# One key tile of four moves to the other row half of TensorE, in an attention stage that shares the array between two streams

## The chip, the cores and the metric

The kernel runs on one core of one Trainium2 chip. The metric is the device time of one launch in microseconds; the kernel before has a median of 4465.57 us over three runs.

## The reference, cut to what matters

The program is one transformer block: layer norm with modulation, attention with a relative bias, and a gated feed-forward whose operands are rounded to FP4 and back. Only the attention stage is touched.

```python
q, k, v = (heads(q_), heads(k_), heads(v_))        # B=4, H=16, L=2048, HD=16
bias = tisa_bias(...)                              # depends on i - j and the head alone
logits = jnp.einsum('bhld,bhmd->bhlm', q, k) * scale + bias[None]
attn = jax.nn.softmax(logits, axis=-1)
out = jnp.einsum('bhlm,bhmd->bhld', attn, v)
```

## The kernel before, in words

An earlier stage writes q, k, v and the bias table to scratch memory; a later one does the feed-forward. Between them the attention stage runs 256 **steps**: 16 heads x 4 batches x 4 chunks of 512 queries. The chunk number inside a group of four steps is called c.

Softmax needs the largest logit of each query row before the exponential. So each step does two streams of work, the first of them two steps ahead of the second (LEAD = 2):

- **Items.** Eight items a step. An item is 128 query rows against half of the keys: two parts of four matmuls each (`max_part`, `p_max<-k_max,q_max`), then one VectorE pass over 1024 columns that adds the bias and takes the maximum (`row_half`, `half_out`). `p_max` has two slots; a semaphore (`s_slot`, or `s_row` for one of the eight) frees a slot for PE.
- **Logits.** Sixteen key tiles of 128 keys a step. A tile is four matmuls of q and k with the row shift (`log_products`, `p_log<-q_log,k_log`) and four of the bias (`log_bias`, `p_log<-bias_win,pick`); then ScalarE takes the exponential (`probs<-p_log`). `p_log` has three banks; the exponential of a tile frees its bank for the tile three entries later (`s_bank`).

The tiles of a step are handled in four groups of four, called **quads** here (j = 0 to 3, tiles n = 0 to 3). In each quad PE also does one group of the product with the values (`p_acc<-probs,v_st`), of the quad two before. It has two **value sets**: `values(0, q)` contracts partitions 0 to 63 and `values(1, q)` partitions 64 to 127, both into the same bank of `p_acc`. A semaphore (`s_pv`) makes each set wait until the one before it is done.

The array is used in tiles of 64 rows by 32 columns. Operands on partitions 0 to 63 use the upper row half, operands on 64 to 127 the lower. Before the change the items and value set 0 are on the upper half (the **item half**), all logits and value set 1 on the lower (the **log half**).

PE's instructions are in the order in which `step` writes them. After quad 1 it also turns the row shifts of the next step (`shift_rows`), and after quad 2 the finished output rows (`out_rows`, four whole-array transposes); each takes one of the three banks. ScalarE copies `p_acc` out after the last tile of quad 1 (`copy_acc`), and the first value set of the next accumulation waits for that copy (`s_acc`). The loop over steps on PE has two steps in its body.

Loads for the logits go out from SyncE's queue (q, k and v) and from GpSimd's (the bias window, the table of sums, and the two shift rows that `store_shift` writes under q). A step starts when its q (`s_qlog`) and its window and shift rows (`s_win`) have landed; the keys of the next group of four steps are loaded in c = 3 and at the start of c = 0.

## Time and profile before

| | |
|---|---|
| three runs | 4465.57, 4467.42, 4437.53 us |
| the profiled execution, its own time | 4481.45 us |
| its span | 4479.7 us |
| mean granted TensorE clock | 0.958 |
| busy, whole span | PE 90%, VectorE 76%, ScalarE 62%, GpSimd 22% |

The span is the time between the first and last instruction that the profile shows; the execution's own time has 1.75 us around it. The attention stage is most of the span. A busy PE in this table means that some matmul was in flight, not that both row halves had work. So the table can't say which half is full; for that one has to look at single instructions, with PE's and ScalarE's side by side.

### The profile page before, as it was taken

Reading aid. Unit: us, or ns where it says so; the run is one execution under the profiler, and the core shown is the slowest. Engines: PE = TensorE matmul, PEld = TensorE weight load, DVE = VectorE, ACT = ScalarE, POOL = GpSimd, SP = SyncE. Lnnn points to the kernel's source line nnn. Section 1 sums busy time; section 2 is a strip of 40 time slices with the busy share of each in tenths; the row PEclk is TensorE's granted clock in tenths of the full one; section 3 lists DMA queues with packets and bytes.
Section 4 is the critical chain, followed back from the end, with each engine's and each line's share of the span. In section 5 each row is a group of like instructions: output and inputs, shape, how many; then the busy total and the mean of one; then the engine's idle time right before and its main releaser. Section 6 shows DMA issues by size and latency. Waiting matters only on the chain. (4 is left out here: it accounts for less than half of the span.)

```text
span 4479.7 us, 174097 instructions
## 1 busy us (share of the span) xinstructions
PE 4036.1 (90%) x69912; PEld 2022.1 (45%) x69912; DVE 3424.8 (76%) x5890; ACT 2755.3 (62%) x5354; POOL 979.2 (22%) x2644
## 2 busy tenths in 40 slices
PE   2397899999999999999999999999999996788888
PEld 1164344444444444444444444444444442455555
DVE  6533777777787877777777877777777775999998
ACT  1154577777777777777777777777777774222222
POOL 0000123222222223232222222232323223000000
PEclk7598899999999999999999999999999998899999
DMA  3244122121212122222212121222222111000000
GB/s 100 61 158 153 41 51 62 46 61 44 61 45 60 47 58 54 51 58 50 60 44 62 44 61 45 59 53 54 56 50 61 45 45 51 9 13 13 13 14 14
DMA packets 391544, 238.25 MB, mean 53 GB/s; under 512 B 275426, under 2 KB 365922, under 8 KB 388962
## 3 DMA queue, kind: packets, MB, share of 16 engines
q0 software_dynamic: 146432, 116.42, 10.4%
q1 hardware_dynamic: 242418, 117.69, 9.7%
q10 hardware_dynamic: 2544, 2.76, 0.2%
q14 instruction: 130, 1.06, 0.1%
q8 instruction: 20, 0.33, 0.0%
HBM read 191.11 MB, written 44.64 MB: 53 GB/s over the span
## 5 line engine op out<-in xcount | busy, mean ns | idle before, releaser
L992 DVE CUSTOM_DVE_ANT_0 half_out<-p_max,sum_tab 128x1024 bf16<-128x1024 f32 x2048 | 2490.0, 1225 | 769.2 <-PE p_max L803 766.2
L969 ACT ACTIVATE probs<-p_log 128x512 f32<-128x512 f32 x4096 | 2223.8, 597 | 796.6 <-PE p_log L824 774.1
L834 PE MATMUL p_acc<-probs,v_st 64*32 64x512 f32 x16384 | 2178.3, 600 | 46.8 <-PEq L792 21.4
L815 PE MATMUL p_log<-q_log,k_log 50*32 50x512 f16 x16384 | 1627.8, 384 | 55.2 <-PEq L792 50.0
L824 PE MATMUL p_log<-bias_win,pick 64*32 64x512 f16 x16384 | 1629.1, 383 | 2.7 <-issue 2.7
L803 PE MATMUL p_max<-k_max,q_max 48*32 48x512 f16 x16384 | 1286.6, 385 | 43.2 <-PEq L792 34.8
L815 PEld LDWEIGHTS p_log<-q_log,k_log 50*32 50x32 f16 x16384 | 494.8, 90 | 874.1 <-issue 729.2
L834 PEld LDWEIGHTS p_acc<-probs,v_st 64*32 64x32 f32 x16384 | 441.0, 105 | 234.1 <-issue 170.7
L803 PEld LDWEIGHTS p_max<-k_max,q_max 48*32 48x32 f16 x16384 | 374.9, 89 | 215.5 <-issue 122.7
L824 PEld LDWEIGHTS p_log<-bias_win,pick 64*32 64x32 f16 x16384 | 425.7, 91 | 91.7 <-issue 23.4
L1047 POOL DMA_DIRECT2D q_log<-shiftT x256 | 163.4, 638 | 1019.5 <-ACT shiftT L960 1013.2
L1307 PE MATMUL p_gu<-wguT,qT 128*128 128x512 f32 (+1 forms) x768 | 322.7, 570 | 0.9 <-DVE src L1250 0.9
L1033 POOL DMA_DIRECT2D bias_win<-g_scr x256 | 179.1, 700 | 243.1 <-PE p_log L824 219.3
L1216 ACT COPY qT<-p_t 128x896 f32<-128x896 f32 x67 | 60.7, 906 | 268.5 <-PE p_t L1299 268.5
L1307 PEld LDWEIGHTS p_gu<-wguT,qT 128*128 128x128 f32 x768 | 142.2, 192 | 156.4 <-issue 126.0
L849 PEld LDWEIGHTS p_log<-ident,accT 128*128 128x128 f32 x1024 | 107.7, 141 | 214.3 <-issue 214.2
L1067 POOL TENSOR_TENSOR o_two<-o_raw 128x136 f32<-128x136 f32 x256 | 109.8, 429 | 398.1 <-ACT o_raw L954 397.9
L1220 ACT ACTIVATE gs<-p_gu 128x704 f32<-128x704 f32 x64 | 48.5, 757 | 239.8 <-PE p_gu L1307 239.8
L1316 PE MATMUL p_dn<-wdg,qT 128*128 (+3 forms) x768 | 191.4, 391 | 2.3 <-ACT qT L1217 2.3
L1299 PE MATMUL p_t<-ident,qd 128*128 128x128 f32 (+1 forms) x536 | 75.6, 286 | 127.9 <-DVE qd L1281 127.9
L1054 POOL TENSOR_SCALAR neg_max<-row_max 128x4 f32<-128x4 f32 x256 | 54.6, 213 | 623.3 <-DVE row_max L1001 623.3
L992 DVE DVE_READ_ACCUMULATOR2_ANT half_max<- 128x1 f32 x2048 | 171.0, 83 | 0.0
(131 smaller groups left out, 2922.5 us busy)
## 6 DMA issues: line engine op xcount, KB each, us to landing
bias_win<-g_scr POOLq DMA_DIRECT2D x256, 316.0 KB, 9.0
sum_tab<-g_sum_scr POOLq DMA_DIRECT2D x64, 496.0 KB, 4.9
q_scr<-part SPq DMA_DIRECT2D x32, 384.0 KB, 2.4
k_scr<-part SPq DMA_DIRECT2D x32, 384.0 KB, 2.7
k_max<-k_scr SPq DMA_DIRECT2D x128, 96.0 KB
q_max<-q_scr SPq DMA_DIRECT2D x256, 48.0 KB
k_log<-k_scr SPq DMA_DIRECT2D x256, 48.0 KB
q_log<-q_scr SPq DMA_DIRECT2D x256, 48.0 KB
```

The costliest lines, as they stand in the source:

```text
L803: last = nc.tensor.matmul(p_max[g * COLS:(g + 1) * COLS, x % 2, part * CH:(part + 1) * CH], q_max[MAX_SIDE:MAX_SIDE + STACK, p, at + g * C ...
L815: nc.tensor.matmul(p_log[g * COLS:(g + 1) * COLS, bank_of(POS_LOG[kt]), :], k_log[LOG_SIDE:LOG_SIDE + rows, at:at + COLS], q_log[LOG_SIDE: ...
L824: last = nc.tensor.matmul(p_log[g * COLS:(g + 1) * COLS, bank_of(POS_LOG[kt]), :], pick[LOG_SIDE:LOG_SIDE + ROWS, :], bias_win[LOG_SIDE:LO ...
L834: last = nc.tensor.matmul(p_acc[g * VW:(g + 1) * VW, :], v_st[r * ROWS:(r + 1) * ROWS, kt, :], probs[r * ROWS:(r + 1) * ROWS, kt, :], star ...
L849: last = nc.tensor.transpose(p_log[:, bank, t * P:(t + 1) * P], accT[:, pr, t * P:(t + 1) * P], ident[:])
L969: nc.scalar.activation(probs[:, kt, :], p_log[:, bank_of(POS_LOG[kt]), :], ACT.Exp).then_inc(s_bank, 1)
L992: nc.vector.tensor_tensor_reduce(out=half_out[:, x % 2, :], in0=p_max[:, x % 2, :], in1=sum_tab[:, h % 2, at:at + HW], scale=1.0, scalar=- ...
L1033: pool.dma_start(bias_win[LOG_SIDE:LOG_SIDE + ROWS, i % 2, :], bass.AP(g_scr, h * G2 + c * CH, [[H * G2, 2], [1, COLS], [1, WIN]])).then_i ...
L1047: pool.dma_start(q_log[at:at + SHIFT_ROWS, s % 2, :].rearrange("r (t p) -> r t p", p=P), shiftT[:, s % 2, :]).then_inc(s_win[s % 2], 16)
L1067: nc.gpsimd.tensor_tensor(o_two[:], o_raw[:, i % 2, :, 0:2, :], o_raw[:, i % 2, :, 2:4, :], ALU.add).then_inc(s_two, 1)
L1307: last = nc.tensor.matmul(p_gu[:, at:end], qT[:, 1 - u, f * P:(f + 1) * P], wguT[:, f, at:end], start=(f == 0), stop=(f == FC - 1))
L1316: last = nc.tensor.matmul(p_dn[:, 0:D], qT[0:rows, u, D + k * P:D + (k + 1) * P], gain, start=(k == 0), stop=(k == FT - 1))
```

## The change

Of each quad, the last tile (n = 3) is taken from the log half to the item half. Near tiles are key tiles 0 to 11 (three a quad, log half); far tiles are key tiles 12 to 15 (one a quad, item half). The item half gets its own copy of q with the shift rows, of the far keys, and of a strip of the bias window. The number of matmuls stays the same, and so do their shapes. The order of PE's work inside a quad changes as well: value set 0 stands behind the products of n = 0 instead of n = 1, both parts of the first item around the bias of n = 2, value set 1 behind them, then tile n = 3, and then the second item whole.

```diff
-        MAX_SIDE, LOG_SIDE = 0, ROWS
+        SIDES = (0, ROWS)
+        TRIO = QUAD - 1
+        FAR = TRIO * NQ
+        side_of = lambda n: 1 if n < TRIO else 0
+        tile_of = lambda j, n: j * TRIO + n if n < TRIO else FAR + j
...
                     def load_q_log(i):
-                        load_rows(q_scr, q_log[:, i % 2, :], LOG_SIDE, i, i % NC * CH, CH, s_qlog[i % 2])
+                        for side in SIDES:
+                            load_rows(q_scr, q_log[:, i % 2, :], side, i, i % NC * CH, CH, s_qlog[i % 2])
+                        h, _, c = of_step(i)
+                        sp.dma_start(bias_win[SIDES[0]:SIDES[0] + ROWS, i % 2, 0:FAR_WIN],
+                                     bass.AP(g_scr, h * G2 + c * CH + FAR_AT, [[H * G2, 2], [1, COLS], [1, FAR_WIN]])).then_inc(
+                                         s_qlog[i % 2], 16)
...
                     def load_k_log(i, j):
-                        at = j * QUAD * P
-                        load_rows(k_scr, k_log[:, at:at + QUAD * P], LOG_SIDE, i, at, QUAD * P, s_klog[j])
+                        at, width = j * TRIO * P, TRIO * P
+                        load_rows(k_scr, k_log[:, at:at + width], SIDES[1], i, at, width, s_klog[j])
+                        at = FAR_AT + j * P
+                        load_rows(k_scr, k_log[:, at:at + P], SIDES[0], i, at, P, s_klog[j])
...
                             for n in range(QUAD):
-                                kt, x = first + n, 2 * j + n // 3
-                                item = more and n in (0, 3)
-                                bank(kt)
-                                log_products(p, kt)
-                                if item:
-                                    slot(x)
-                                    max_part(x, p, 0)
-                                if n == 1:
-                                    if has_values:
-                                        if q > 0:
-                                            take(s_pv, 1)
-                                        elif not begins:
-                                            take(s_acc, 1)
-                                        if p == (0 if q < 2 else 1):
-                                            take(s_vload[q], 16 * V_DMAS)
-                                        values(0, q)
-                                log_bias(p, kt)
-                                if item:
-                                    max_part(x, p, 1)
-                            if has_values:
-                                take(s_pv, 1)
-                                values(1, q)
+                                bank(first + n)
+                                log_products(p, j, n)
+                                if n == 0 and has_values:
+                                    if q > 0:
+                                        take(s_pv, 1)
+                                    elif not begins:
+                                        take(s_acc, 1)
+                                    if p == (0 if q < 2 else 1):
+                                        take(s_vload[q], 16 * V_DMAS)
+                                    values(0, q)
+                                if n == 2 and more:
+                                    slot(2 * j)
+                                    max_part(2 * j, p, 0)
+                                log_bias(p, j, n)
+                                if n == 2 and more:
+                                    max_part(2 * j, p, 1)
+                                if n == 2 and has_values:
+                                    take(s_pv, 1)
+                                    values(1, q)
+                            if more:
+                                slot(2 * j + 1)
+                                for part in range(HB):
+                                    max_part(2 * j + 1, p, part)
...
-                            if kt == 2 * QUAD - 1 and i:
+                            if kt == QUAD + 2 and i:
                                 copy_acc(i - 1)
...
-                       bass.AP(g_scr, h * G2 + c * CH, [[H * G2, 2], [1, COLS], [1, WIN]])).then_inc(
+                       bass.AP(g_scr, h * G2 + c * CH, [[H * G2, 2], [1, COLS], [1, NEAR_WIN]])).then_inc(
...
-                        at = LOG_SIDE + STACK
-                        pool.dma_start(q_log[at:at + SHIFT_ROWS, s % 2, :].rearrange("r (t p) -> r t p", p=P),
-                                       shiftT[:, s % 2, :]).then_inc(s_win[s % 2], 16)
+                        for side in SIDES:
+                            at = side + STACK
+                            pool.dma_start(q_log[at:at + SHIFT_ROWS, s % 2, :].rearrange("r (t p) -> r t p", p=P),
+                                           shiftT[:, s % 2, :]).then_inc(s_win[s % 2], 16)
```

The values are loaded in two pieces a quad too (three near tiles and one far), and the semaphore of finished logits is split into one a side.

On PE, in the first quad of the loop body, from the value set to the next one, before. L815 is the products, L834 a value set, L824 the bias, L803 a part of an item:

```order
L834 MATMUL p_acc<-probs,v_st 32x512 x4
L824 MATMUL p_log<-bias_win,pick 32x512 x4
L815 MATMUL p_log<-q_log,k_log 32x512 x4
L824 MATMUL p_log<-bias_win,pick 32x512 x4
L815 MATMUL p_log<-q_log,k_log 32x512 x4
L795 ISA
L803 MATMUL p_max<-k_max,q_max 32x512 x4
L824 MATMUL p_log<-bias_win,pick 32x512 x4
L803 MATMUL p_max<-k_max,q_max 32x512 x4
L834 MATMUL p_acc<-probs,v_st 32x512 x4
```

And the same quad after the change, from value set 0 to the end of the quad (L832 the products, L852 a value set, L842 the bias, L820 a part of an item):

```order
L852 MATMUL p_acc<-probs,v_st 32x512 x4
L842 MATMUL p_log<-bias_win,pick 32x512 x4
L832 MATMUL p_log<-q_log,k_log 32x512 x4
L842 MATMUL p_log<-bias_win,pick 32x512 x4
L832 MATMUL p_log<-q_log,k_log 32x512 x4
L820 MATMUL p_max<-k_max,q_max 32x512 x4
L842 MATMUL p_log<-bias_win,pick 32x512 x4
L820 MATMUL p_max<-k_max,q_max 32x512 x4
L852 MATMUL p_acc<-probs,v_st 32x512 x4
L832 MATMUL p_log<-q_log,k_log 32x512 x4
L842 MATMUL p_log<-bias_win,pick 32x512 x4
```

Value set 0 now has the bias of the quad's first tile behind it, and value set 1 is followed by the far tile and (one more row, eight matmuls) by the second item.

On ScalarE, around the copy of the finished values, before:

```order
L954 COPY o_raw<-p_log 128x272
L969 ACTIVATE probs<-p_log 128x512 x12
L948 COPY accT<-p_acc 128x512
L960 COPY shiftT<-p_log 8x128
L969 ACTIVATE probs<-p_log 128x512 x4
```

and after:

```order
L973 COPY o_raw<-p_log 128x272
L988 ACTIVATE probs<-p_log 128x512 x11
L967 COPY accT<-p_acc 128x512
L988 ACTIVATE probs<-p_log 128x512
L979 COPY shiftT<-p_log 8x128
L988 ACTIVATE probs<-p_log 128x512 x4
```

The copy of `p_acc` now stands ahead of the exponential of tile n = 3 of quad 1.

On SyncE's queue, the steps c = 3 and c = 0, before:

```order
L697 DMA k_log<-k_scr 48x1x512 x3
L714 DMA v_st<-v_scr 128x4x16
L697 DMA q_log<-q_scr 48x1x512
L697 DMA k_log<-k_scr 48x1x512
L697 DMA q_max<-q_scr 48x1x512
L714 DMA v_st<-v_scr 128x4x16 x3
```

and, from the q of c = 0 on, after:

```order
L705 DMA q_log<-q_scr 48x1x512 x2
L711 DMA bias_win<-g_scr 64x1x992
L705 DMA k_log<-k_scr 48x1x384
L705 DMA k_log<-k_scr 48x1x128
L705 DMA q_max<-q_scr 48x1x512
L730 DMA v_st<-v_scr 128x3x16
L730 DMA v_st<-v_scr 128x16
```

Every step has two more DMAs there, every load of keys or values one more.

## Rows read from the trace of the kernel before

**Rows 1.** The page, part 1: busy time, share of the span, instructions
```profile
PE 4036.1 (90%) x69912; PEld 2022.1 (45%) x69912; DVE 3424.8 (76%) x5890; ACT 2755.3 (62%) x5354; POOL 979.2 (22%) x2644
```

**Rows 2.** Busy time by engine in the attention stage: PE, PEld, DVE, ACT, POOL, clock, DMA
```profile
480.00:3760.00 3280.00, 3173.06 (x66502) 1502.41 (x66490) 2520.69 (x4562) 2446.08 (x4850) 952.08 (x2600) 0.99 0.22 53
```

**Rows 3.** The exponentials of the stage: ns min/median/max, first and last start
```profile
L969 ACT ACTIVATE probs<-p_log x4096: 582/598/609, 470.8 to 3759.7; 128x512 f32<-128x512 f32 x196
```

**Rows 4.** The page, part 5: busy, mean ns | idle before, releaser
```profile
L992 DVE CUSTOM_DVE_ANT_0 half_out<-p_max,sum_tab 128x1024 bf16<-128x1024 f32 x2048 | 2490.0, 1225 | 769.2 <-PE p_max L803 766.2
L969 ACT ACTIVATE probs<-p_log 128x512 f32<-128x512 f32 x4096 | 2223.8, 597 | 796.6 <-PE p_log L824 774.1
```

**Rows 5.** Timeline of ScalarE, one step (c = 2): start, us, count, idle before
```profile
1737.71 0.60 ACT L969 ACTIVATE probs<-p_log 128x512 f32<-128x512 f32 x1 [0.66 <-PE p_log L824]
1738.83 2.23 ACT L969 ACTIVATE probs<-p_log 128x512 f32<-128x512 f32 x4 [0.52 <-PE p_log L824]
1741.39 1.57 ACT L969 ACTIVATE probs<-p_log 128x512 f32<-128x512 f32 x3 [0.34 <-PE p_log L824]
1742.84 0.60 ACT L948 COPY accT<-p_acc 128x512 f32<-128x512 f32 x1
...
1749.91 0.60 ACT L969 ACTIVATE probs<-p_log 128x512 f32<-128x512 f32 x1 [0.17 <-PE p_log L824]
```

**Rows 6.** Timeline of PE in the same step, value set 1 to value set 1
```profile
1738.94 1.03 PE L834 MATMUL p_acc<-probs,v_st 64*32 64x512 f32 x8
...
1739.80 0.39 PE L815 MATMUL p_log<-q_log,k_log 50*32 50x512 f16 x4
...
1740.02 0.39 PE L824 MATMUL p_log<-bias_win,pick 64*32 64x512 f16 x4
1740.21 0.63 PE L834 MATMUL p_acc<-probs,v_st 64*32 64x512 f32 x4
...
1740.45 0.39 PE L824 MATMUL p_log<-bias_win,pick 64*32 64x512 f16 x4
1740.64 0.62 PE L834 MATMUL p_acc<-probs,v_st 64*32 64x512 f32 x2
...
1741.20 0.40 PE L815 MATMUL p_log<-q_log,k_log 50*32 50x512 f16 x4
...
1741.41 0.40 PE L824 MATMUL p_log<-bias_win,pick 64*32 64x512 f16 x4
...
1741.63 1.04 PE L834 MATMUL p_acc<-probs,v_st 64*32 64x512 f32 x8
```

**Rows 7.** Timeline of PE, the step's other quads
```profile
1743.74 0.63 PE L834 MATMUL p_acc<-probs,v_st 64*32 64x512 f32 x4
...
1744.97 1.06 PE L834 MATMUL p_acc<-probs,v_st 64*32 64x512 f32 x8
1745.96 0.66 PE L849 MATMUL p_log<-ident,accT 128*128 128x128 f32 x4
1746.55 0.40 PE L815 MATMUL p_log<-q_log,k_log 50*32 50x512 f16 x4
...
1748.39 1.04 PE L834 MATMUL p_acc<-probs,v_st 64*32 64x512 f32 x8
...
1751.14 1.03 PE L834 MATMUL p_acc<-probs,v_st 64*32 64x512 f32 x8
```

**Rows 8.** Timeline of PE across the end of the loop body
```profile
1760.54 1.04 PE L834 MATMUL p_acc<-probs,v_st 64*32 64x512 f32 x8
...
1763.78 1.03 PE L834 MATMUL p_acc<-probs,v_st 64*32 64x512 f32 x8
```

**Rows 9.** Issues of q_log on SyncE; landing of the window (L1033); PE at a late start
```profile
L697 SPq DMA_DIRECT2D q_log<-q_scr x226: 691/718/747, 707.4 to 3596.2; - x113
...
DMA to landing us min/median/max: 8.3/9.0/14.3
...
1815.36 0.62 PE L815 MATMUL p_log<-q_log,k_log 50*32 50x512 f16 x4 [4.10 <-PEq L792]
```

More of the change, by code:

```diff
@@ L627, in adaln_block_kernel @@
             sb, ps = held(st), psum(st)
-            bias_win = sb("bias_win", [P, 2, WIN], fp16)
+            bias_win = sb("bias_win", [P, 2, NEAR_WIN], fp16)
             sum_tab = sb("sum_tab", [P, 2, TW], fp32)
@@ L662, in adaln_block_kernel @@
             s_mx = [sem(f"s_mx{r}") for r in range(2)]
-            s_log = sem("s_log")
+            s_log = [sem(f"s_log{r}") for r in range(2)]
             s_slot, s_row, s_mg, s_sh, s_shT = (sem(n) for n in ("s_slot", "s_row", "s_mg", "s_sh", "s_shT"))
@@ L807, in max_part, with log_products @@
+                                                    k_max[SIDES[0]:SIDES[0] + STACK, to:to + CH],
+                                                    start=True, stop=True, tile_position=(SIDES[0], g * COLS))
                         if part == HB - 1:
                             last.then_inc(s_mx[x % 2], 1)
-                    def log_products(p, kt):
-                        rows = STACK + SHIFT_ROWS
+                    def log_products(p, j, n):
+                        kt, at0, rows = tile_of(j, n), SIDES[side_of(n)], STACK + SHIFT_ROWS
@@ new lines, in log_bias @@
+                    def log_bias(p, j, n):
+                        kt, at0 = tile_of(j, n), SIDES[side_of(n)]
+                        for g in range(GROUPS):
+                            y = kt * P + g * COLS - (0 if side_of(n) else FAR_AT)
+                            last = nc.tensor.matmul(p_log[g * COLS:(g + 1) * COLS, bank_of(POS_LOG[j * QUAD + n]), :],
+                                                    pick[at0:at0 + ROWS, :],
+                                                    bias_win[at0:at0 + ROWS, p, y:y + CH],
+                                                    start=False, stop=True, tile_position=(at0, g * COLS))
+                        last.then_inc(s_log[side_of(n)], 1)
```

72 lines of the change are left out of this document (35 added, 37 removed).

## The prediction

> **What bounds the kernel now.** I read the page first, then the stage by windows, then one step instruction by instruction, PE and ScalarE side by side. The page has PE busy for 90% of the span [rows 1], and the attention stage has it busy for 3173 of 3280 us [rows 2]. That looks like a full PE, and it isn't: it counts any matmul in flight on either row half. The 4096 exponentials start between 470.8 and 3759.7 us [rows 3], so a step of 16 takes 3288.9/256 = 12.85 us on average. VectorE and ScalarE both wait for PE, 766 and 774 us in all [rows 4]; neither is the bound.
>
> The step of [rows 5] takes 1749.91 - 1737.71 = 12.20 us. Measured from one value set 1 to the next, its quads take 2.69 [rows 6], 3.34 (the shift's quad), 3.42 (the quad with the output transposes) and 2.75 us [rows 6, 7], together 12.20. Where the loop body ends, the last becomes 1763.78 - 1760.54 = 3.24 [rows 8].
>
> How full are the halves? A group of four fp16 matmuls holds its half 0.215 us (1741.20 to 1741.41 to 1741.63, each start behind the one before), a value set 0.86 (1738.94 until the products at 1739.80) [rows 6]. Log half: eight groups and a value set, 1.72 + 0.86 = 2.58 us a quad. Item half: four groups and a value set, 1.72. So the log half is nearly full in a plain quad, with 0.1 us to spare, and has 0.8 to spare in the other two.
>
> But the plain quad's 2.69 us is a circle of waits too. Value set 1 starts at 1738.94; 0.86 later the products of n = 0 follow, 0.22 later their bias, which ends at 1740.41; the exponential starts at 1740.46 (the last of four in a row that end at 1741.06) [rows 5, 6]. The products of n = 3 need that bank, and start at 1741.20, 0.14 after the exponential's end. Then 0.21 for them and 0.22 for their bias, and value set 1 starts again at 1741.63. Taking work off the log half shortens only some links of this.
>
> **A second thing in the rows decides the case.** The bias of n = 1 starts at 1740.45 and ends at 1740.84, but its exponential starts at 1741.39, with ScalarE idle for 0.34 us before it [rows 5, 6]. What ends just ahead of 1741.39 is value set 0: 1740.64 + 0.62 = 1741.26. Value set 0 stands ahead of that bias in program order. So a matmul's signal comes only when everything ahead of it on PE has ended, even on the other half. This isn't one odd row: idle of 0.52 us stands ahead of the same tile one quad earlier [rows 5].
>
> **The change part by part.** Matmuls are neither added nor removed. The halves become even: six groups and a value set each, 1.29 + 0.86 = 2.15 us a quad. If fullness were the bound, a plain quad would lose up to 0.5 us. Two waits stand above that.
>
> First, the two value sets still wait for each other. A set takes 1.05 us from start to end (1740.21 to 1741.26), and the next starts 0.24 after the end (1739.97 to 1740.21) [rows 6]. Two of each are 2 x (1.05 + 0.24) = 2.58 us, the floor of a plain quad.
>
> Second, value set 0 now stands ahead of the bias of n = 0, so the exponential of n = 0, which before was the one tile that wasn't held, is now held until set 0 ends. From there the circle is: set 0, 1.05; exponential 0.13 later (1741.26 to 1741.39); its length 0.60; bank to products of n = 3, 0.14; then on the item half the far tile's two groups and the second item's two, 4 x 0.215 = 0.86; and only then is the half free for set 0 of the next quad. Sum 1.05 + 0.13 + 0.60 + 0.14 + 0.86 = 2.78 us. That is above the floor and above today's 2.69 and 2.75. Both plain quads together: 5.56 against 5.44, **+0.12 us a step**.
>
> The shift's quad, with T for the start of set 1, 0.24 behind the end of set 0. The exponential of n = 0 starts at T - 0.11, the next two 0.485 apart (three take 1.57: 0.60 + 2 x 0.485 [rows 5]), the last of them at T + 0.86. The moved copy of `p_acc` follows at T + 1.35; its own wait, set 1's end at T + 1.04, is over. It ends at T + 1.95. Before, the copy started 1.21 behind set 1 (1742.84 against 1741.63), so putting it one place ahead gives nothing back: the three exponentials ahead of it are late. Set 0 came 0.30 behind the copy's end (1743.44 to 1743.74) [rows 5, 7]: T + 2.25, plus 1.05 and 0.24 is T + 3.54. Against 3.34 this is **+0.20**; were the 0.30 only 0.14, it would be +0.04. I take +0.16.
>
> The quad with the transposes, which need the whole array: before, they start 0.99 behind set 1 [rows 7], that is 0.13 after the log half is free. Now the item half is the later one: T + 0.63 (products of n = 3) + 0.86 = T + 1.49, transposes at T + 1.62, products 0.59 behind their start (1745.96 to 1746.55 [rows 7]) at T + 2.21, set 0 behind them, plus 1.29: T + 3.50. Against 3.42 this is **+0.08**. A long wait before goes (set 1 waited there for the log half), but a later start of the transposes takes its place.
>
> The loop's end costs 3.24 - 2.75 = 0.49 today; the items now close the body and their issue waits for the bank of n = 3, so I take the same 0.49 and bound it by 0.2 and 0.8, half of that a step.
>
> VectorE's items stay 8 a step, 1.225 us each [rows 4]; two a quad are 2.6 us with the small work, just under 2.78. ScalarE is 4 x 0.485 = 1.94 a quad. Both are hidden.
>
> DMA: two more issues a step on SyncE at 0.72 us [rows 9], and in c = 3 and c = 0 up to five more; some 12 issues in a step of 12.6 us, 8 us. They hide, since q is asked for a step ahead. The extra store of shift rows on GpSimd is issued with half a step to spare. The window is narrower (2016 columns for 2528) but its strip comes in addition, on SyncE's queue ahead of the keys. The queue has one tight spot: at the turn of some groups of four PE stood 4.10 us, and the window's landing goes up to 14.3 us from 9.0 [rows 9]. All late starts cost today 12.85 - (12.20 + 0.49/2) = 0.4 us a step, 0.4 x 256 = 104 us. More descriptors can make this worse or, with the narrower window, better: bounds -30 and +100 us, and I take 0, since the usual landing of 9.0 leaves 3 us.
> The Trainium skill, DMA: Bandwidth & Descriptors, section on why a DMA increments its semaphore by 16, says that a transfer whose slowest dimension is 2 runs on two DMA engines. No run here shows that for the strip; by it the strip would fall on few engines and the upper bound would be the nearer one.
>
> **The sum.** +0.12 + 0.16 + 0.08 = +0.36 us a step, x 256 = +92 us on the profiled 4481.45 us: 4573. The median of the runs lies 15.9 below the profiled time, so 4573.5 - 15.9 = 4558 us, 2.1% slower.
>
> **The rivals.**
> *The signal isn't held (faster).* If the bias of n = 0 signals when it ends itself, its exponential runs 0.8 us earlier, the far tile never waits for its bank, and only the floor of 2.58 is left: plain quads 5.16 (-0.28), the shift's quad about 3.25 (-0.09), the last as today. -0.37 x 256 = -95 us: 4371 us. For it: the halves do overlap, products and value sets start within 0.02 us of each other. Against it: the idle time of [rows 5]. It decides from the first quad on. I give it 0.15, and 0.05 more to a gain of this size by a way that I don't see.
> The Trainium skill, TensorEngine Tiling (Array Packing), Key Properties, says that tiles operate independently; taken for the signals as well this is that rival. The trace agrees for the starts and not for the signals, where the exponential came 0.55 us behind its bias's end.
> *No change.* The circle's links are each read to some 0.03 us; four quads a step can be off by 0.1 together, and if the second item starts early in a gap the circle loses 0.2. Then the two orders come out alike, within 1%: 4430 to 4510. I give 0.20.
> *The loads bind (slower still).* The strip and the second q stand ahead of the keys in SyncE's queue; if at each turn of four steps (64 of them) the first quad starts 2 us late, that is +128 us on top of the forecast, 4686 us. It decides when a landing of 9 becomes one of over 12. For it: the 4.10 us at one turn. Against it: other turns have no idle time. 0.10.
> *The circle as computed:* 0.50, with 4515 to 4620 as its own range.
>
> **How the numbers follow.** The measurement tells about 1% from no change. Slower by over 1%: 0.47 of the circle's 0.50 and the loads' 0.10, 0.57. Within 1%: 0.20 and 0.03, 0.23. Faster: 0.20. The range goes down to 4400, which takes in no change and the upper part of a gain, and up to 4660.
>
> **What the profile after would show.** Right: ScalarE in groups of four exponentials a quad, the first 0.13 behind the end of value set 0; value set 0 behind the last item part; a plain quad of 2.78; VectorE and ScalarE still waiting for PE. Wrong: an exponential of n = 0 that starts before value set 0 ends; a plain quad near 2.6; more idle time of PE ahead of the products at the start of c = 0, with a lower clock behind it.

## The result, and the profile after

| | before | after |
|---|---|---|
| median | 4464.01 us (4 runs, 4437.53 to 4467.42) | 4723.84 us (4 runs, 4710.79 to 4745.60) |
| ratio, 95% interval | 1 | 1.0588 (1.0552 to 1.0624) |
| profiled execution, span | 4481.45, 4479.7 us | 4745.60, 4743.8 us |
| granted TensorE clock | 0.958 | 0.938 |

The change costs 260 us, 5.9%. The forecast was 4558, which is +92 on the profiled execution; the range ended at 4660.

The page after (part 1, then two groups of part 5: busy, mean ns | idle before), and the busy times of the stage in a window as in [rows 2]:

```profile
PE 4200.9 (89%) x69912; PEld 2179.0 (46%) x69912; DVE 3444.9 (73%) x5892; ACT 2675.3 (56%) x5354; POOL 1115.2 (24%) x2901
...
L1011 DVE CUSTOM_DVE_ANT_0 half_out<-p_max,sum_tab 128x1024 bf16<-128x1024 f32 x2048 | 2506.0, 1225 | 1013.5 <-PE p_max L820 979.8
...
L988 ACT ACTIVATE probs<-p_log 128x512 f32<-128x512 f32 x4096 | 2164.8, 603 | 1081.2 <-PE p_log L842 1080.7
```

```profile
480.00:4000.00 3520.00, 3323.01 (x66205) 1654.35 (x66186) 2539.72 (x4562) 2350.85 (x4818) 1079.96 (x2839) 0.96 0.22 57
```

VectorE and ScalarE do the same work as in [rows 4] and wait longer for PE: 980 us for 766, 1081 for 774. In the window PE stands idle for 3520 - 3323 = 197 us, where [rows 2] has 3280 - 3173 = 107, and its clock is 0.96 for 0.99. So two things can have grown: the path through a step, and the stops between.

Two steps without a stop separate them. ScalarE after the change (start, us, engine, line, count, idle before):

```profile
1870.13 2.06 ACT L988 ACTIVATE probs<-p_log 128x512 f32<-128x512 f32 x4 [1.35 <-PE p_log L842]
1872.90 1.57 ACT L988 ACTIVATE probs<-p_log 128x512 f32<-128x512 f32 x3 [0.71 <-PE p_log L842]
...
1876.43 2.06 ACT L988 ACTIVATE probs<-p_log 128x512 f32<-128x512 f32 x4 [0.88 <-PE p_log L842]
...
1879.94 2.07 ACT L988 ACTIVATE probs<-p_log 128x512 f32<-128x512 f32 x4 [0.71 <-PE p_log L842]
...
1882.90 2.07 ACT L988 ACTIVATE probs<-p_log 128x512 f32<-128x512 f32 x4 [0.89 <-PE p_log L842]
...
1895.97 1.57 ACT L988 ACTIVATE probs<-p_log 128x512 f32<-128x512 f32 x3 [1.35 <-PE p_log L842]
```

These steps take 12.77 and 13.07 us, 12.92 on average. Before, the same two were 12.20 (from 1737.71 to 1749.91, [rows 5]) and 12.64: 12.42. That is +0.50 a step, +128 us. All of the exponentials together, after:

```profile
L988 ACT ACTIVATE probs<-p_log x4096: 591/598/642, 471.7 to 4021.2; 128x512 f32<-128x512 f32 x196
```

They span 3549.5 us; 256 x 12.92 is 3307.5, so **late starts** take 242 us. Before they took 3288.9 - 256 x 12.42 = 109 us [rows 3]. That is +133. The two terms, 128 and 133, make 261 of the 264 us between the profiled executions. (Late starts below are all worked out so, with each kernel's own undisturbed steps.)

What PE waited for in the whole run (line waited for: us in total, times, longest), after:

```profile
PE p_max L820 <- PEq L809: 110.8, 43, 33.9
PE p_log L832 <- PEq L809: 94.0, 74, 7.1
```

Of the first row, 11 waits (36.7 us) lie ahead of the first exponential. From there on the item keys stop PE 32 times, for 74.1 us in all.

One of these stops, on PE, and the stage's clock in it and behind it (windows: length, busy PE, PEld, DVE, ACT, POOL, then the clock):

```profile
1849.35 0.40 PE L820 MATMUL p_max<-k_max,q_max 48*32 48x512 f16 x4 [2.70 <-PEq L809]
...
1851.11 1.11 PE L867 MATMUL p_log<-ident,accT 128*128 128x128 f32 x4
```

```profile
1846.50:1849.30 2.80, 0.15 (x8) 0.00 (x0) 0.00 (x0) 1.08 (x2) 1.65 (x5) 1.00 0.14 46
1849.30:1852.80 3.50, 3.46 (x52) 1.87 (x60) 2.44 (x4) 1.58 (x3) 0.01 (x1) 0.65 0.03 10
1857.00:1869.80 12.80, 12.50 (x261) 6.19 (x259) 10.23 (x20) 9.23 (x19) 4.17 (x11) 1.00 0.22 57
```

The item at 1849.35 is the first of this step that reads the second half of the item keys. SyncE's queue asked for those in the step before (two issues of 0.70 us, the second of which ends this row at 1839.51):

```profile
1831.93 7.58 SPq L705 DMA_DIRECT2D k_max<-k_scr  x2
```

So they came some 10.5 us after their issue. PE stands for 2.70 us, and in the 3.5 us behind it the granted clock is 0.65: most of that stretch ran at 1.2 GHz, and the four transposes took 1.11 us where [rows 7] has 0.66. This stop cost more than its wait.

### The profile page after: what moved, and what is told of

Read it like the earlier page. It is cut to its first block and busy times, and to the rows that moved or that the text cites. A ratio compares the mean times of both kernels' runs of the same rounds, so it can differ in the third digit from the quotient of the medians.

```text
span 4743.8 us, 176078 instructions
## 1 busy us (share of the span) xinstructions
PE 4200.9 (89%) x69912; PEld 2179.0 (46%) x69912; DVE 3444.9 (73%) x5892; ACT 2675.3 (56%) x5354; POOL 1115.2 (24%) x2901
## 5 line engine op out<-in xcount | busy, mean ns | idle before, releaser
L988 ACT ACTIVATE probs<-p_log 128x512 f32<-128x512 f32 x4096 | 2164.8, 603 | 1081.2 <-PE p_log L842 1080.7
L852 PE MATMUL p_acc<-probs,v_st 64*32 64x512 f32 x16384 | 2248.6, 618 | 17.9 <-PEq L809 6.1
L832 PE MATMUL p_log<-q_log,k_log 50*32 50x512 f16 x16384 | 1670.3, 394 | 109.7 <-PEq L809 94.0
L842 PE MATMUL p_log<-bias_win,pick 64*32 64x512 f16 x16384 | 1671.8, 391 | 0.0
L820 PE MATMUL p_max<-k_max,q_max 48*32 48x512 f16 x16384 | 1316.8, 389 | 114.1 <-PEq L809 110.8
L832 PEld LDWEIGHTS p_log<-q_log,k_log 50*32 50x32 f16 x16384 | 498.8, 91 | 964.2 <-issue 840.3
L820 PEld LDWEIGHTS p_max<-k_max,q_max 48*32 48x32 f16 x16384 | 564.0, 94 | 480.6 <-issue 197.7
L852 PEld LDWEIGHTS p_acc<-probs,v_st 64*32 64x32 f32 x16384 | 416.3, 106 | 215.0 <-issue 151.2
L1067 POOL DMA_DIRECT2D q_log<-shiftT x512 | 298.3, 583 | 836.0 <-ACT shiftT L979 835.3
L842 PEld LDWEIGHTS p_log<-bias_win,pick 64*32 64x32 f16 x16384 | 434.2, 93 | 59.8 <-issue 29.5
L1074 POOL TENSOR_SCALAR neg_max<-row_max 128x4 f32<-128x4 f32 x256 | 54.5, 213 | 702.6 <-DVE row_max L1020 702.6
L867 PE MATMUL p_log<-ident,accT 128*128 128x128 f32 x1024 | 182.1, 305 | 0.0
```

Of the source, the lines that this page charges most:

```text
L820: last = nc.tensor.matmul(p_max[g * COLS:(g + 1) * COLS, x % 2, part * CH:(part + 1) * CH], q_max[SIDES[0]:SIDES[0] + STACK, p, at + g * C ...
L832: nc.tensor.matmul(p_log[g * COLS:(g + 1) * COLS, bank_of(POS_LOG[j * QUAD + n]), :], k_log[at0:at0 + rows, at:at + COLS], q_log[at0:at0 + ...
L842: last = nc.tensor.matmul(p_log[g * COLS:(g + 1) * COLS, bank_of(POS_LOG[j * QUAD + n]), :], pick[at0:at0 + ROWS, :], bias_win[at0:at0 + R ...
L852: last = nc.tensor.matmul(p_acc[g * VW:(g + 1) * VW, :], v_st[r * ROWS:(r + 1) * ROWS, kt, :], probs[r * ROWS:(r + 1) * ROWS, kt, :], star ...
L867: last = nc.tensor.transpose(p_log[:, bank, t * P:(t + 1) * P], accT[:, pr, t * P:(t + 1) * P], ident[:])
L988: nc.scalar.activation(probs[:, kt, :], p_log[:, bank_of(POS_LOG[kt]), :], ACT.Exp).then_inc(s_bank, 1)
```

## The experiments

Each was timed in three rounds against the kernel before on the same chip (its medians there: 4457.74 to 4464.63 us).

| kernel | median us | ratio (95%) | undisturbed steps | late starts |
|---|---|---|---|---|
| before | 4464.0 | 1 | 12.20 / 12.64 | 109 |
| before, window in two DMAs | 4374.8 | 0.981 (0.977-0.985) | 12.20 / 12.64 | 11 |
| after | 4723.8 | 1.059 (1.055-1.062) | 12.77 / 13.07 | 242 |
| after, window and strip in two | 4501.5 | 1.010 (1.007-1.013) | 12.77 / 13.08 | 2 |
| after, window alone in two | 4502.0 | 1.009 (1.007-1.012) | 12.77 / 13.08 | 3 |
| after, strip alone in two | 4611.2 | 1.034 (1.032-1.037) | 12.77 / 13.08 | 93 |
| new order alone | 4540.4 | 1.018 (1.014-1.022) | 12.37 / 12.89 | 120 |
| far tile alone, old order | 4519.0 | 1.014 (1.010-1.017) | 12.11 / 12.62 | 146 |
| after, bias ahead of set 0 | 4397.6 | 0.986 (0.984-0.988) | 11.14 / 11.75 | 257 |
| the same, loads in two | **4134.0** | 0.926 (0.924-0.929) | 11.14 / 11.75 | 12 |
| the latter, copy in its old place | 4278.8 | 0.959 (0.957-0.961) | 11.73 / 12.33 | 7 |
| the latter, all tiles on the log half | 4296.1 | 0.963 (0.960-0.965) | 12.09 / 12.10 | 16 |
| before, window in two, bias ahead of set 0 | 4329.0 | 0.970 (0.968-0.972) | 12.08 / 12.42 | 12 |
| after, loads in two, item ahead of far tile | 4340.3 | 0.973 (0.971-0.975) | 12.06 / 12.42 | 14 |
| the same with bias ahead of set 0 | 4140.5 | 0.928 (0.926-0.930) | 11.27 / 11.65 | 15 |

A cell of undisturbed steps has the length of an even and of an odd step that comes most often in the profiled execution, to some 0.04 us. Late starts belong to that execution too. A median and a profiled execution differ by up to 22 us, and the kernel before moves by 7 us from chip to chip, so a difference of 20 us between two rows with a whole window says little. With the window in two the runs of a kernel lie within 9 us.

### The loads

**Before, the window in two DMAs.** The window is one DMA of two 32-row parts; here each part has its own.

```diff
-                        pool.dma_start(bias_win[LOG_SIDE:LOG_SIDE + ROWS, i % 2, :],
-                                       bass.AP(g_scr, h * G2 + c * CH, [[H * G2, 2], [1, COLS], [1, WIN]])).then_inc(
-                                           s_win[i % 2], 16)
+                        for part in range(2):
+                            at = LOG_SIDE + part * COLS
+                            pool.dma_start(bias_win[at:at + COLS, i % 2, :],
+                                           bass.AP(g_scr, part * H * G2 + h * G2 + c * CH, [[1, COLS], [1, WIN]])).then_inc(
+                                               s_win[i % 2], 16)
```

> The kernel before, with each bias window loaded by two DMAs of 32 rows (one a part of the bias) instead of one of 64 rows; nothing else. Theory (loads): in the kernel before about 104 us of the stage are late starts of steps, nearly all at steps 7 and 8 of each head, because a window of 64 rows moves slowly (landing 9.0 us) and holds up the keys that share its way. A window in two pieces lands sooner, and most of the late starts go: about 4380 us. Rival (the late starts come from the table of sums or from SyncE's issue times, not from the window): no change, 4464 us within 0.5%, or some us more for one more issue a step on GpSimd.

4374.8 us, as expected, and 83 us under the kernel before on the same chip (4457.7). The page's DMA part (count, KB each, us to landing) and the whole run of exponentials:

```profile
bias_win<-g_scr POOLq DMA_DIRECT2D x512, 158.0 KB, 3.7
```

```profile
L969 ACT ACTIVATE probs<-p_log x4096: 581/597/611, 463.7 to 3653.8; 128x512 f32<-128x512 f32 x196
```

A landing of 3.7 us for the 9.0 of [rows 9]. The steps are the same, and the late starts have gone from 109 to 3190.1 - 3179.5 = 11 us. The loads behind the window land earlier too: the values in 2.0 us for 5.7, the shift rows in 1.7 for 3.7 (medians). Nearly all late starts of the kernel before were this one DMA's doing.

**After, window and strip in two DMAs each.** The same edit on both of its bias loads.

```diff
+                        for part in range(2):
+                            at = SIDES[0] + part * COLS
+                            sp.dma_start(bias_win[at:at + COLS, i % 2, 0:FAR_WIN],
+                                         bass.AP(g_scr, part * H * G2 + h * G2 + c * CH + FAR_AT, [[1, COLS], [1, FAR_WIN]])).then_inc(
+                                             s_qlog[i % 2], 16)
```

> The changed kernel, with the window and the strip each loaded by two DMAs of 32 rows; the order on PE is that of the changed kernel. Theory: of the 260 us that the change cost, about 130 are late starts of steps (k = 2, 7, 10, 15 of each head) that the strip and the doubled loads cause, and all 243 us of late starts go down to 60 or less: about 4545 us. Rival (the loss is all in PE's order): the time stays at 4724 us within 1%.

4501.5 us: 222 us less than after, by this edit alone. Late starts are 2 us and the steps are untouched. So against the kernel before with its own window split (4374.8) the rest of the change costs 127 us, 0.50 a step: the same +128 that the timelines gave.

**Window alone, strip alone.** Which of the two loads is it?

```diff
-            Q_DMAS, QLOG_DMAS, SHIFT_DMAS, WIN_DMAS, K_DMAS, KLOG_DMAS, V_DMAS = 1, 3, 2, 1, 1, 2, 2
+            Q_DMAS, QLOG_DMAS, SHIFT_DMAS, WIN_DMAS, K_DMAS, KLOG_DMAS, V_DMAS = 1, 3, 2, 2, 1, 2, 2
...
```

> The changed kernel with the window alone in two DMAs of 32 rows; the strip stays one of 64. It tells the two loads apart. Theory (the window is the slow one, as in the kernel before, where splitting it took the late starts from 109 to 9 us): most of the 243 us of late starts go, to 30 us or less, about 4515 us, near the 4501 with both split. Rival (the strip and the doubled q and keys hold up SyncE's queue by themselves): over 100 us of late starts stay, 4600 us or more.

> The changed kernel with the strip alone in two DMAs of 32 rows; the window stays one of 64. Theory (the window is the slow one, the strip only adds to what stands behind it): the late starts fall to what the kernel with the old window and the doubled q and keys has, some 130 to 180 us of the 243, about 4640 us. Rival (the strip is the cause): 4501 us within 1%.

4502.0 and 4611.2. What PE waited for with the window alone in two, and its DMA row; then the waits with the strip alone in two:

```profile
PE p_max L820 <- PEq L809: 31.5, 11, 28.6
...
PE p_log L832 <- PEq L809: 19.6, 57, 4.8
```

```profile
bias_win<-g_scr POOLq DMA_DIRECT2D x512, 126.0 KB, 3.2
```

```profile
PE p_max L822 <- PEq L811: 91.2, 43, 33.9
...
PE p_log L834 <- PEq L811: 21.9, 58, 4.9
```

With the window in two, the strip may stay whole at no cost. With the window whole and the strip in two, 93 us of late starts are left, about what the kernel before has (109). So the increase takes both: a whole window, and a whole strip beside it. The doubled loads of q and keys, which stay in all four kernels, cost nothing that shows: with window and strip in two, 2 us are left.

In each of these kernels 11 of the waits for item keys lie ahead of the first exponential. Behind it these keys stop PE for 74.1 us after the change, for 54.5 with the strip in two, and not at all with the window in two.

### The order on PE

**The new order alone**, with the sides and loads of before, and the moved copy.

```diff
-        SIDES = (0, ROWS)
-        TRIO = QUAD - 1
+        MAX_SIDE, LOG_SIDE = 0, ROWS
...
-                        for side in SIDES:
-                            load_rows(q_scr, q_log[:, i % 2, :], side, i, i % NC * CH, CH, s_qlog[i % 2])
+                        load_rows(q_scr, q_log[:, i % 2, :], LOG_SIDE, i, i % NC * CH, CH, s_qlog[i % 2])
```

> PE's new order and the moved copy of p_acc alone: all tiles stay on the log half, with the loads of the kernel before. Theory (held signal): the exponential of n = 0 is held until value set 0 ends, and on the log half the tile n = 3 now also queues behind value set 1; a plain quad is about 2.85 us, a step about 12.95 against 12.42, the late starts stay at about 104 us: 4464 + 0.53 x 256 = 4600 us. Rival (the loss is all in the added loads): 4464 us within 1%.

4540.4 us, 60 under what I expected. Late starts are much as before (120), the steps +0.21. The plain quad came out at 2.62 us where I had 2.85, since the second item runs on its own half while the log half is busy with tile n = 3; the last came out at 2.96.

**The far tile alone**, in the order of before.

```diff
+                                kt, x = first + n, 2 * j + n // 3
+                                item = more and n in (0, 3)
...
-                                if n == 0 and has_values:
+                                if n == 1:
+                                    if has_values:
```

> The far tile on the item half with all its loads, but PE's order of the kernel before (item, value set 0 behind the products of n = 1, item, value set 1) and the copy of p_acc in its old place. Theory (held signal): the exponential of n = 0 isn't held, so the plain quad falls to the floor of two value sets, 2.58 us, and a step to about 11.8 against 12.92 of the changed kernel; the late starts stay as in the changed kernel (243 us): 4724 - 1.1 x 256 = about 4440 us. Rival (order doesn't matter, the far half or its loads do): 4724 us within 1%.

4519.0 us, 79 above what I expected, and both terms were wrong. The steps are 12.37 on average where I had 11.8, so the exponential of n = 0 wasn't the only thing in the way: the plain quad is 2.71, and the exponential of n = 1 still starts 0.12 behind value set 0, as in [rows 5]. Against that, late starts are 146 us where I had 243. Steps of 12.11 and 12.62 for 12.20 and 12.64: an emptier log half is worth 0.05 us a step while value set 0 stands ahead of the bias of n = 1. Neither half of the change is a gain alone, and their steps' costs (+0.21 and -0.05) don't add up to +0.50: only with both does the second item queue behind the far tile on one half, ahead of value set 0. Against the new order alone the plain quad goes from 2.62 to 2.77 and the transposes' quad from 3.27 to 3.51; the shift's quad is 3.53 in both.

The late starts don't add up either. The new order with the old loads has 120 us, the new loads in the old order 146, so alone they add 11 and 37 to the 109 of before; together they add 133. The stops at the item keys, 74.1 us after the change, are absent here but for one of 0.8 us. The lost time thus hangs on the loads and the order together. Why the keys come late in just this order isn't shown.

**The bias of n = 0 ahead of value set 0**, all else as after. This asks about the signal directly. If a matmul's signal comes only when everything ahead of it has ended, one line's move frees the exponential of n = 0.

```diff
                                 log_products(p, j, n)
+                                if n == 2 and more:
+                                    slot(2 * j)
+                                    max_part(2 * j, p, 0)
+                                log_bias(p, j, n)
                                 if n == 0 and has_values:
...
                                     values(0, q)
-                                if n == 2 and more:
-                                    slot(2 * j)
-                                    max_part(2 * j, p, 0)
-                                log_bias(p, j, n)
```

> The changed kernel with one swap on PE: in n = 0 of each quad the bias stands ahead of value set 0 instead of behind it. Loads as in the changed kernel. Theory (held signal): the exponential of n = 0 is free of value set 0, so the bank of the far tile n = 3 is free long before it is wanted, the circle of 2.78 us goes, and the plain quad falls to the floor of the two value sets, 2.58; the quad with the transposes to about 3.0, a step from 12.92 to about 11.8. The late starts grow a little, since loads take the same time in shorter steps (243 to about 300 us): 4724 - 1.1 x 256 + 60 = about 4500 us. Rival (value set 0 later by one group on the log half only costs; the circle isn't what bounds): 4724 us or up to 2% more.

> The swap of the run before, and the window and the strip each in two DMAs of 32 rows. Theory (held signal and loads together): no late starts, a step of about 11.8: 4501 - 1.1 x 256 = about 4220 us, faster than the kernel before by over 5%. Rival (something else bounds once the circle is gone, VectorE's items of 2.6 us a quad or SyncE's queue): between 4300 and 4500 us.

4397.6 with the loads as after (-326 us), **4134.0** with loads in two (-368 against the same loads in the change's order): 7.4% under the kernel before. They are 102 and 86 us under what I expected, since the undisturbed step is 11.45 on average for the 11.8 that I had. With the loads whole, 257 us of late starts stay: most even steps are longer than the undisturbed 11.14, and their last quad has a median of 2.70 us for 2.34 with the loads in two. ScalarE in one step of the kernel with loads in two, and two of its value set circles on PE:

```profile
1598.98 4.25 ACT L990 ACTIVATE probs<-p_log 128x512 f32<-128x512 f32 x7 [0.28 <-PE p_log L844]
```

```profile
1599.70 0.63 PE L854 MATMUL p_acc<-probs,v_st 64*32 64x512 f32 x4
...
1600.12 0.63 PE L854 MATMUL p_acc<-probs,v_st 64*32 64x512 f32 x4
...
1600.93 0.63 PE L854 MATMUL p_acc<-probs,v_st 64*32 64x512 f32 x4
...
1602.16 0.63 PE L854 MATMUL p_acc<-probs,v_st 64*32 64x512 f32 x4
```

Seven exponentials run with no gap of note, where after had groups of four with 0.71 to 0.89 between. Value sets start every 1.23 us (1599.70, 1600.93, 1602.16), and a set is 1.05 of it: a quad of 2.46 is the floor of two value sets that wait for each other, and the plain quad (median 2.43) is on it. The forecast had that floor at 2.58, with 0.24 for the handoff that is 0.18 here.

**The same on the kernel before** (its window in two DMAs): value set 0 behind the bias of n = 1.

```diff
                                 if item:
                                     slot(x)
                                     max_part(x, p, 0)
+                                log_bias(p, kt)
                                 if n == 1:
...
                                         values(0, q)
-                                log_bias(p, kt)
```

> The kernel before with the window in two DMAs, and with value set 0 one place later: behind the bias of n = 1 instead of ahead of it. A test of the held signal by itself. Theory: the exponential of n = 1 starts some 0.05 us after its bias's end instead of 0.55, in every quad; the time rises all the same, since set 0 now starts one group later and set 1 waits for it: about +0.13 us a plain quad, 4375 + 0.36 x 256 = about 4465 us. Rival (ScalarE waited there for something else, say its own issue or a bank): the exponential of n = 1 keeps its gap behind the bias.

I expected a loss and got 4329.0, 46 us less. ScalarE in one step:

```profile
1672.15 2.24 ACT L969 ACTIVATE probs<-p_log 128x512 f32<-128x512 f32 x4 [1.11 <-PE p_log L824]
```

In [rows 5] the exponential of n = 0 stands alone at 1737.71 and the next comes 1.12 later; here four follow one another at once. So the hold on n = 1 was value set 0, and n = 1 is free when the set stands behind. The 1024 quads of each execution say the same. In the kernel before, the exponential of n = 1 starts 0.12 us behind the end of a value set and 0.65 behind the end of its own bias (medians); here it starts 0.11 behind its own bias. The trace's semaphore records show it too: in [rows 6] the bias of n = 1 ends at 1740.84, and the semaphore is raised at 1741.36, behind the set's own (1741.31). The hold isn't gone, it has moved: now the exponential of n = 2 starts 0.15 behind the set's end (median), and until then ScalarE has the one of n = 1 to do.

The loss that I expected, a later value set 0, didn't come. On PE, one quad later:

```profile
1674.46 0.39 PE L824 MATMUL p_log<-bias_win,pick 64*32 64x512 f16 x4
1674.60 0.63 PE L834 MATMUL p_acc<-probs,v_st 64*32 64x512 f32 x4
1674.68 0.39 PE L815 MATMUL p_log<-q_log,k_log 50*32 50x512 f16 x4
1674.89 0.39 PE L824 MATMUL p_log<-bias_win,pick 64*32 64x512 f16 x4
```

Value set 0 starts 0.29 us ahead of the bias of n = 1 (1674.89), which stands ahead of it in the program. The set doesn't wait for work of the other half to start, so its new place in the program doesn't make it late.

**No far tile, bias first, window in two**: what is the far tile's half worth once the order is right?

```diff
-                                kt, x = first + n, 2 * j + n // 3
-                                item = more and n in (0, 3)
-                                bank(kt)
...
+                                bank(first + n)
+                                log_products(p, first + n)
+                                if n == 2 and more:
+                                    slot(2 * j)
+                                    max_part(2 * j, p, 0)
+                                log_bias(p, first + n)
```

> The new order with the bias of n = 0 ahead of value set 0, but all four tiles on the log half; window in two DMAs. It prices the far tile's half by itself, against the run with both splits and the swap. Theory: starts keep program order over both halves, and the log half holds 2.58 us a quad, so the second item waits for the bias of n = 3 behind value set 1, and value set 0 for the bias of n = 0 behind that: a plain quad of about 2.8, a step of about 12.9, 4375 + 0.5 x 256 = about 4500 us, some 280 us over the same order with the far tile. Rival (the half of the tile doesn't matter once the signal is free): within 1% of that run.

4296.1 us, 204 under what I expected, so the far tile's move is worth 4296 - 4134 = 162 us in this order and not 280. The plain quad is 2.85 here, near the 2.8 expected, and 2.43 with the far tile; the other quads are shorter than I had them (a step of 12.10 for 12.9). The log half's own work is 2.58 in the forecast's count. The 0.27 between it and 2.85 wasn't traced to its cause: in the quad shown at the end of this document the log half stands for 0.26 ahead of the bias of n = 2 (from 1662.79 + 0.215 to 1663.27), and the first item precedes that bias in the program.

**The copy back in its old place**, all else as in the best kernel.

```diff
-                            if kt == QUAD + 2 and i:
+                            if kt == 2 * QUAD - 1 and i:
```

> The best kernel so far (bias of n = 0 ahead of value set 0, both loads split) with the copy of p_acc behind the exponential of n = 3 again, as in the kernel before. It prices the one edit on ScalarE. Theory: value set 0 of the shift's quad waits for the copy, which comes one exponential later, 0.49 us: 4134 + 0.45 x 256 = about 4250 us. Rival (the copy is covered by the wait for the end of value set 1): 4134 us within 1%.

4278.8: the copy's move is worth 145 us, near the 4250 expected. ScalarE, here and then with the copy moved:

```profile
1659.66 0.58 ACT L969 COPY accT<-p_acc 128x512 f32<-128x512 f32 x1
```

```profile
1603.28 0.59 ACT L969 COPY accT<-p_acc 128x512 f32<-128x512 f32 x1
```

Counted from the step's first exponential (1654.77 and 1598.98) that is 4.89 us against 4.30, and the step is 0.59 longer: value set 0 of the next accumulation waits for it.

**The second item ahead of the far tile**: the circle cut at its other end, with the bias of n = 0 left behind set 0.

```diff
+                                if n == TRIO and more:
+                                    slot(2 * j + 1)
+                                    for part in range(HB):
+                                        max_part(2 * j + 1, p, part)
...
-                            if more:
-                                slot(2 * j + 1)
-                                for part in range(HB):
-                                    max_part(2 * j + 1, p, part)
```

> The changed kernel with both loads split and the second item of each quad ahead of the far tile instead of behind it; value set 0 stays ahead of the bias of n = 0, so the exponential stays held. Theory (the circle of 2.78 us runs through exponential, far tile, second item, value set 0): two of its four groups leave it, and the plain quad falls to about 2.5 (floor 2.46 to 2.58); the quad with the transposes loses some 0.3 to 0.4, the shift's quad nothing, since it waits for the copy. A step from 12.92 to about 12.0: 4501 - 0.9 x 256 = about 4270 us. Rival (the held exponential alone costs the time, or the step start): 4501 us within 1%.

> The same place of the second item in the kernel with the bias of n = 0 ahead of value set 0 and both loads split (4134 us). Theory: the circle is already cut there, so taking the item forward gives little: 4134 us within 1%, or slower by the wait for the item's slot, which now comes earlier. Rival (two cuts add up): some 200 us less.

4340.3, 70 above the 4270 expected: the plain quad fell from 2.77 to 2.56, since the item's 0.43 leaves the circle and the two value sets bind next (the forecast's floor was 2.58). The shift's quad stayed at 3.53, as expected; that it waits there for the copy is my reading. With both cuts 4140.5, no better than the bias alone. Two cuts of one circle give one gain, the larger one: 161 and 368 us apart, 361 together.

## Why the prediction was wrong

The direction was right, and the path through a step came near: +92 us forecast, +128 measured. The time wasn't right, by one term.

- **The step that failed** is the loads: "All late starts cost today ... 104 us ... bounds -30 and +100 us, and I take 0, since the usual landing of 9.0 leaves 3 us." They measured 109 before and 242 after, +133 for the 0 in the sum, past the upper bound. With the window's load in two on both sides 11 and 3 are left, and the whole change is +127 us there. I looked at who waits at a step's start (q, window, shift rows); much of the lost time came at the item keys (74.1 us of stops), whose second half is under way beside the window and the strip. I also priced the loads without the order on PE: the same loads in the old order add 37 us, within my bounds. The rival "the loads bind" had the right size, 128 us on top of the forecast (4686), but put it at every turn of four steps, and had 0.10. Its size is luck in part. Its cause was half right: of what stands ahead of the keys the strip matters, the second q doesn't.
- The margin was read wrong as well. A median landing that leaves 3 us says nothing of a load that lands beside others: [rows 9] has 14.3 us as the longest, and 104 us were lost already. The loss was in the sum as a number, and I never asked which load caused it.
- The Trainium skill, DMA: Bandwidth & Descriptors, section "Why a DMA increments its semaphore by 16 and not by 1", says that the slowest dimension of a transfer decides on how many DMA engines it runs. By that rule I estimate 2 for the window in its old form and 16 with 32 rows in front. The trace agrees in time (9.0 us against 3.7, 8.2 against 3.2); how many engines took part no row here shows. The prediction used the rule for the strip alone, and said that by it the upper bound would be nearer. The strip did count: in two DMAs it took late starts from 242 to 93. But it counts only beside a whole window, to which I didn't apply the rule.
- **The circle: right.** Forecast 2.78 for the plain quad, measured 2.77. Its links, on PE and ScalarE in one quad after the change:

```profile
1857.79 0.40 PE L832 MATMUL p_log<-q_log,k_log 50*32 50x512 f16 x4
1858.01 0.40 PE L842 MATMUL p_log<-bias_win,pick 64*32 64x512 f16 x4
1858.23 0.40 PE L820 MATMUL p_max<-k_max,q_max 48*32 48x512 f16 x4
...
1858.44 0.39 PE L820 MATMUL p_max<-k_max,q_max 48*32 48x512 f16 x4
...
1858.66 0.61 PE L852 MATMUL p_acc<-probs,v_st 64*32 64x512 f32 x4
...
1859.09 0.61 PE L852 MATMUL p_acc<-probs,v_st 64*32 64x512 f32 x4
...
1859.88 1.06 PE L852 MATMUL p_acc<-probs,v_st 64*32 64x512 f32 x8
```

```profile
1857.05 2.07 ACT L988 ACTIVATE probs<-p_log 128x512 f32<-128x512 f32 x4 [0.86 <-PE p_log L842]
1859.83 1.57 ACT L988 ACTIVATE probs<-p_log 128x512 f32<-128x512 f32 x3 [0.71 <-PE p_log L842]
```

  The exponential of n = 0 starts at 1857.05 and is 0.60 long; 0.14 later the far products at 1857.79; 0.87 for them, their bias and the item; value set 0 at 1858.66, ended at 1859.70; the next exponential 0.13 behind it. 2.78.
- **Shift's quad and transposes' quad: right in even steps.** 3.54 and 3.50 forecast, 3.53 and 3.51 measured (1872.90 to 1876.43 to 1879.94 above). In odd steps the shift's quad is 3.38. The sum took +0.16 for the shift's quad, where its own working gave +0.20. The copy's move, to which the prediction gave nothing, wasn't tried in this order; it is worth 145 us in the kernel with the bias first.
- **The last quad: missed by 0.18.** Forecast as a plain one, 2.78; measured 2.96 in even steps. Across the step's end on PE:

```profile
1881.11 0.61 PE L820 MATMUL p_max<-k_max,q_max 48*32 48x512 f16 x8
1881.38 0.40 PE L832 MATMUL p_log<-q_log,k_log 50*32 50x512 f16 x4
1881.72 0.63 PE L852 MATMUL p_acc<-probs,v_st 64*32 64x512 f32 x4
```

  The eight item matmuls are through at 1881.11 + 2 x 0.215 = 1881.54, but set 0 starts at 1881.72. It is now the second piece of work of the step, right behind the waits with which a step starts; that these make the gap is my reading and wasn't tried alone. The new order alone has the same 2.96. At the end of an odd step the quad is 3.42 where the forecast had 2.78 + 0.49 = 3.27, but the shift's quad of these steps is 0.16 shorter than forecast. So whole odd steps came out as forecast (13.07 for 13.09), and even ones 0.17 longer (12.77 for 12.60). That, the 0.04 left out of the sum for the shift's quad, and an odd step of before that measured 12.64 for the forecast's 12.69 make up the 36 us between 92 and 128.
- **"The signal isn't held", given 0.15: false.** Moving the bias ahead of value set 0 gained 326 and 368 us on two forms of the new kernel and 46 on the old one. That was the one line between this change and a gain, and the prediction had seen it as a cost (2.78 against the floor) without pricing its removal.

## What to carry to other kernels

Before you add loads to a queue, price the late starts that are there already and find the one transfer behind them: here it was a DMA with 2 as its slowest dimension, and cutting it in two was worth 89 us before the change and 222 after. Don't price added loads apart from the order of the work that they feed: here the two cost 11 and 37 us of late starts apart and 133 together. Where two streams share an engine that signals in program order, put the short piece whose consumer is waiting ahead of the long one, and only then move work between the halves: the same move of a tile cost 0.29 us a step behind a held exponential (12.63 to 12.92, the new order without and with it) and saved 0.65 without one (12.10 to 11.45, 162 us in all). Write a period down as a circle of waits: it told the plain quad to 0.01 us, though not the quad at the step's end, and two cuts of one circle gave one gain.

## What the runs showed of the hardware

- PE's signals come in program order across the two row halves, its starts don't. In the kernel with no far tile and bias first, the second item stands behind tile n = 3 in the program:

```profile
1663.83 0.40 PE L803 MATMUL p_max<-k_max,q_max 48*32 48x512 f16 x4
...
1664.04 0.40 PE L803 MATMUL p_max<-k_max,q_max 48*32 48x512 f16 x4
1664.36 0.39 PE L815 MATMUL p_log<-q_log,k_log 50*32 50x512 f16 x4
```

  The item starts 0.53 us ahead of the products that precede it; its half is free and theirs holds value set 1. The Trainium skill, TensorE: Matmul & The Clock Gate, Part 3, says that matmuls keep program order in start and end. The runs agree for the end, as the signals show it, and differ for the start.
- A DMA of 64 rows in two parts took 8.2 us (252 KB) where two of 32 rows took 3.2. On the kernel before, loads near it landed sooner as well (the values in 2.0 us for 5.7); on the changed kernel the medians of the values (2.8 for 2.9) and of the shift rows (2.2) stayed, and the longest landing of the shift rows fell from 7.4 to 4.5.
- A stop of 2.70 us on PE was followed by 3.5 us at a granted clock of 0.65.
